# Query stage: other transfers and head-by-head weight splits at its start; slot attention: the two pair products issued side by side

### Which function is being tuned?

```python
# cross attention, 16 heads; hidden_q is layernorm(x)
q_hk = (hidden_q @ Wq.T).reshape(Bv, Sv, H, K)
q_big = jnp.einsum('bshk,hkq->bshq', q_hk, w_kc_q)
q_big = _apply_rope(q_big, sin_q[None, :, None, :], cos_q[None, :, None, :])
kv_r = _apply_rope(kv_c, sin_k[None], cos_k[None])
q_r = jnp.einsum('bshq,hqr->bhsr', q_big, W_qr)
k_r = jnp.einsum('bld,hdr->bhlr', kv_r, W_kr)
...
# slot attention, one step of each scan over time (hk and hv are the states)
hk = hk * g_t[:, :, None, :] + k_t[..., None] * p_t[:, :, None, :]
ok = jnp.einsum('bhk,bhkm->bhm', q_t, hk)
...
hv = hv * g_t[..., None] + p_t[..., None] * v_t[:, :, None, :]
ov = jnp.einsum('bhm,bhmv->bhv', softmax(ok), hv)
```

### Which lines change?

In the query stage x comes in two transfers of two tiles, on two queues, in place of four on one; the norm's statistics and rstd are computed two tiles at a time. The tables for the queries are issued by SyncE right behind the first piece of wq, those for the keys behind the fold weights, and no longer by ScalarE after x has landed. Of the first piece of wq, ScalarE and VectorE split heads 0 and 1 ahead of the rows; heads 2 and 3 are split after them, their low halves on GpSimd. The Gelu of a bias moves from the start into step 4. In slot attention the second product writes the other half of pair_ps, and the first product of the next unit moves from between z and the turn of the slots to the end of the step, right ahead of the second product.

```diff
--- before.py
+++ after.py
@@ -113,8 +113,8 @@
         query_ps = [ps(f"query_ps{n}", [P, ROWS]) for n in range(2)]
         tile_ps = q_ps + query_ps
 
-        x_loaded = [sem(f"q_x_loaded{i}") for i in range(NT)]
-        ident_loaded, rotation_loaded = sem("q_ident_loaded"), sem("q_rotation_loaded")
+        x_loaded = [sem(f"q_x_loaded{r}") for r in range(2)]
+        ident_loaded, rotation_loaded, k_rotation_loaded = sem("q_ident_loaded"), sem("q_rotation_loaded"), sem("q_k_rotation_loaded")
         wq_loaded, wkq_loaded = ([sem(f"q_{n}_loaded{k}") for k in range(PIECES)] for n in ("wq", "wkq"))
         raw_loaded = [sem(f"q_raw_loaded{k}") for k in range(3)]
         names = ("g_loaded", "o_loaded", "omap_folded", "rows_ready", "rows_turned", "xt_high_ready", "xt_low_ready",
@@ -127,6 +127,7 @@
 
 
         FOLD_AT = (-1, 0)
+        GELU_AT = 4
         FA = NP // len(FOLD_AT)
 
         own = range(1, H, 2)
@@ -155,11 +156,11 @@
         def over_batches(table):
             return table.unsqueeze(2).to_broadcast([QC, 2, B, S])
 
+        x_tiles = w["x"].rearrange("b s d -> (b s) d").rearrange("(i p) d -> p i d", p=P)
+
         @block.sync
         def _(sp):
-            tiles = w["x"].rearrange("b s d -> (b s) d").rearrange("(i p) d -> i p d", p=P)
-            for i in range(NT):
-                sp.dma_start(x_sb[:, i, :], tiles[i]).then_inc(x_loaded[i], 16)
+            sp.dma_start(x_sb[:, 0:2, :], x_tiles[:, 0:2, :]).then_inc(x_loaded[0], 16)
 
             def load_wq(k):
                 until(sp, s["wq_low_ready"], HG * (k - 1))
@@ -170,9 +171,13 @@
                 sp.dma_start(wkq_raw[k % 2], w["wkq"][k]).then_inc(wkq_loaded[k], 16)
 
             load_wq(0)
+            for n in ("cos_q", "sin_q"):
+                sp.dma_start(rotation[n][:], w[n]).then_inc(rotation_loaded, 16)
             load_wkq(0)
             load_wq(1)
             sp.dma_start(fold_w[:, 0:NP * (CQ + CD)], w["fold"]).then_inc(s["g_loaded"], 16)
+            for n in ("cos_k", "sin_k"):
+                sp.dma_start(rotation[n][:], w[n]).then_inc(k_rotation_loaded, 16)
             for k in range(2):
                 half = slice(k * B // KB // 2, (k + 1) * B // KB // 2)
                 sp.dma_start(raw[:, half, :, :, :].rearrange("p n b c d -> p n (b c d)"), w["ctx"][:, half, :]).then_inc(raw_loaded[k], 16)
@@ -187,26 +192,29 @@
             load_wq(3)
             load_wkq(3)
             sp.wait_ge(s["o_loaded"], 32)
+            sp.wait_ge(rotation_loaded, 32)
+            sp.wait_ge(k_rotation_loaded, 32)
 
         @block.scalar
         def _(act):
             act.dma_start(ident[:, :], w["ident"]).then_inc(ident_loaded, 16)
+            act.dma_start(x_sb[:, 2:4, :], x_tiles[:, 2:4, :]).then_inc(x_loaded[1], 16)
             act.dma_start(e_sb["b1"][:, :], w["b1"]).then_inc(s["b1_loaded"], 16)
-            act.wait_ge(x_loaded[NT - 1], 16)
-            for n, to in rotation.items():
-                act.dma_start(to[:], w[n]).then_inc(rotation_loaded, 16)
-
-            act.wait_ge(s["b1_loaded"], 16)
-            act.activation(e_sb["gelu_b1"][:, :], e_sb["b1"][:, 1:CH], ACT.Gelu)
 
             act.wait_ge(wq_loaded[0], 16)
-            act.activation(wq[0][:, 0, :, :], wq_raw[0], ACT.Copy).then_inc(s["wq_high_ready"], HG)
+            for h in range(2):
+                act.activation(head_weights(h, 0), raw_weights(h), ACT.Copy).then_inc(s["wq_high_ready"], 1)
             for i in range(NT):
                 act.wait_ge(s["rows_turned"], i + 1)
                 act.activation(xt[0][:, :, i * P:(i + 1) * P], tile_ps[i][:, 0:D].rearrange("p (c r) -> p c r", c=DC),
                                ACT.Copy).then_inc(s["xt_high_ready"], 1)
+            for h in range(2, HG):
+                act.activation(head_weights(h, 0), raw_weights(h), ACT.Copy).then_inc(s["wq_high_ready"], 1)
 
             def step(t, at):
+                if t == GELU_AT:
+                    act.wait_ge(s["b1_loaded"], 16)
+                    act.activation(e_sb["gelu_b1"][:, :], e_sb["b1"][:, 1:CH], ACT.Gelu)
                 if at(3) is not None:
                     h = at(3)
                     act.wait_ge(s["q_done"], h + 1)
@@ -245,9 +253,14 @@
         def _(pool):
             pool.memset(minus_half[:, :], -0.5).then_inc(s["power_ready"], 1)
             pool.wait_ge(s["power_ready"], 1)
-            pool.wait_ge(s["eps_added"], 1)
-            pool.tensor_tensor(rstd[:, :], moments[:, :, 1], minus_half[:, :], ALU.pow).then_inc(s["rstd_done"], 1)
-            pool.wait_ge(rotation_loaded, 16 * len(rotation))
+            for r in range(2):
+                pool.wait_ge(s["eps_added"], r + 1)
+                pool.tensor_tensor(rstd[:, 2 * r:2 * r + 2], moments[:, 2 * r:2 * r + 2, 1], minus_half[:, 0:2], ALU.pow).then_inc(s["rstd_done"], 1)
+            for h in range(2, HG):
+                pool.wait_ge(s["wq_high_ready"], h + 1)
+                pool.wait_ge(s["wq_low_ready"], h)
+                pool.tensor_tensor(head_weights(h, 1), raw_weights(h), head_weights(h, 0).bitcast(F32), ALU.subtract).then_inc(s["wq_low_ready"], 1)
+            pool.wait_ge(rotation_loaded, 32)
 
             def step(t, at):
                 if at(1) is not None and at(1) not in own:
@@ -260,6 +273,7 @@
                     pool.wait_ge(s["wq_high_ready"], h + 1)
                     pool.tensor_tensor(head_weights(h, 1), raw_weights(h), head_weights(h, 0).bitcast(F32), ALU.subtract).then_inc(s["wq_low_ready"], 1)
                 if t in keys_at:
+                    pool.wait_ge(k_rotation_loaded, 32)
                     piece = keys_at[t]
                     pool.wait_ge(raw_loaded[min(piece // (B // KB // 2), 2)], 16)
                     rotate_keys(pool, s, raw, turning, rotation, keys, piece, list(keys_at).index(t))
@@ -344,26 +358,28 @@
 
         @block.vector
         def _(dve):
+            for r in range(2):
+                dve.wait_ge(x_loaded[r], 16)
+                for i in (2 * r, 2 * r + 1):
+                    dve.bn_stats(stats[:, i, :], x_sb[:, i, :]).then_inc(s["stats_done"], 1)
+                dve.wait_ge(s["stats_done"], 2 * r + 2)
+                for i in (2 * r, 2 * r + 1):
+                    dve.bn_aggr(moments[:, i, :], stats[:, i, :]).then_inc(s["moments_ready"], 1)
+                dve.wait_ge(s["moments_ready"], 2 * r + 2)
+                dve.tensor_scalar(moments[:, 2 * r:2 * r + 2, 1], moments[:, 2 * r:2 * r + 2, 1], EPS, None, ALU.add).then_inc(s["eps_added"], 1)
             for i in range(NT):
-                dve.wait_ge(x_loaded[i], 16)
-                dve.bn_stats(stats[:, i, :], x_sb[:, i, :]).then_inc(s["stats_done"], 1)
-            dve.wait_ge(s["stats_done"], NT)
-            for i in range(NT):
-                dve.bn_aggr(moments[:, i, :], stats[:, i, :]).then_inc(s["moments_ready"], 1)
-            dve.wait_ge(s["moments_ready"], NT)
-            dve.tensor_scalar(moments[:, :, 1], moments[:, :, 1], EPS, None, ALU.add).then_inc(s["eps_added"], 1)
-            dve.wait_ge(s["rstd_done"], 1)
-            for i in range(NT):
+                dve.wait_ge(s["rstd_done"], i // 2 + 1)
                 dve.tensor_scalar(rows[:, i, :], x_sb[:, i, :], moments[:, i, 0:1], rstd[:, i:i + 1], ALU.subtract, ALU.mult).then_inc(s["rows_ready"], 1)
 
 
-            dve.wait_ge(s["wq_high_ready"], HG)
-            dve.tensor_tensor(wq[1][:, 0, :, :], wq_raw[0], wq[0][:, 0, :, :].bitcast(F32), ALU.subtract).then_inc(s["wq_low_ready"], HG)
+            for h in range(2):
+                dve.wait_ge(s["wq_high_ready"], h + 1)
+                dve.tensor_tensor(head_weights(h, 1), raw_weights(h), head_weights(h, 0).bitcast(F32), ALU.subtract).then_inc(s["wq_low_ready"], 1)
             for i in range(NT):
                 dve.wait_ge(s["xt_high_ready"], i + 1)
                 high, low = (half[:, :, i * P:(i + 1) * P] for half in xt)
                 dve.tensor_tensor(low, tile_ps[i][:, 0:D].rearrange("p (c r) -> p c r", c=DC), high.bitcast(F32), ALU.subtract).then_inc(s["xt_low_ready"], 1)
-            dve.wait_ge(rotation_loaded, 16 * len(rotation))
+            dve.wait_ge(rotation_loaded, 32)
 
             def step(t, at):
                 if at(1) is not None:
@@ -916,14 +932,27 @@
 
             def second_product(u):
                 pe.wait_ge(s["prob_t_ready"], u + 1)
-                pe.wait_ge(s["first_ready"], upto(u + 2))
                 until(pe, s["second_ready"], u)
+                until(pe, s["first_ready"], upto(u + 2))
                 for j in range(2):
                     for e in range(2):
                         a = e * M
-                        last = pe.matmul(pair_ps[:, e, j * P:(j + 1) * P], slots_t[u % 2][a:a + M, j, :], prob_t[a:a + M, j, :],
+                        last = pe.matmul(pair_ps[:, e, (2 + j) * P:(3 + j) * P], slots_t[u % 2][a:a + M, j, :], prob_t[a:a + M, j, :],
                                          start=True, stop=True)
```

(28 more changed lines are left out.)

### What did one profiled run look like?

The page is one execution under the profiler, slowest core; times in us unless marked ns, Lnnn a source line. Parts: engine busy times, 40 slices in busy tenths (PEclk is TensorE's granted clock), DMA queues, the critical chain, the costliest instruction groups (busy, mean ns, idle before and its releaser), DMA issues. The chain is left out here.

```text
span 439.1 us, 7940 instructions; the slowest of 8 cores (434.1 to 439.1 us)
## 1 busy us (share of the span) xinstructions
PE 398.7 (91%) x2701; PEld 309.8 (71%) x2701; DVE 269.7 (61%) x576; ACT 207.9 (47%) x584; POOL 185.9 (42%) x252
## 2 busy tenths in 40 slices
PE   4999999877999999888999999999999977979996
PEld 4764444235777767577889889999999865747984
DVE  2365778744756575523777777777777787526232
ACT  0454444245665655414455565556555544226431
POOL 1068779721385855102644654464444442120000
PEclk9799999995999999999999999999999999989999
DMA  6938100006600000013000500040012000000001
GB/s 180 278 128 275 38 1 0 0 1 224 240 2 1 2 2 1 0 54 163 1 0 2 216 1 1 2 175 0 1 41 87 1 1 0 2 1 1 0 1 48
DMA packets 6474, 23.91 MB, mean 54 GB/s; under 512 B 2075, under 2 KB 3876, under 8 KB 5412
## 3 DMA queue, kind: packets, MB, share of 16 engines
q1 hardware_dynamic: 5636, 23.03, 15.4%
q10 hardware_dynamic: 800, 0.39, 0.3%
HBM read 22.89 MB, written 0.52 MB: 53 GB/s over the span
## 5 line engine op out<-in xcount | busy, mean ns | idle before, releaser
L896 POOL TENSOR_TENSOR group_low<-staging,group_high 128x512 fp32r<-128x512 f32 (+1 forms) x18 | 33.2, 1858 | 37.5 <-ACT group_high L1164 37.5
L303 PE MATMUL q_big_ps<-q_q_full,staging 128*96 128x512 f32 x64 | 30.9, 606 | 3.3 <-DVE q_straight L392 3.3
L592 ACT ACTIVATE a_weights<-a_score_ps,a_peak 128x257 f32<-128x257 f32 x64 | 29.9, 483 | 0.9 <-DVE a_peak L688 0.9
L633 POOL TENSOR_TENSOR a_left_over<-keys,a_weights 128x128 f32<-128x128 f32 x32 | 13.0, 406 | 40.8 <-ACT a_weights L592 40.7
L70 PE MATMUL s_vg_ps<-group_low,rows_high 128*128 128x512 f32 x64 | 28.0, 438 | 1.9 <-ACT s_values L1130 1.8
L392 DVE TENSOR_TENSOR q_straight<-q_big_ps,q_crossed 96x512 f32<-96x512 f32 x32 | 20.5, 679 | 14.5 <-POOL q_crossed L256 14.4
L1095 ACT ACTIVATE s_prob<-s_ok 128x256 f32<-128x256 f32 x16 | 6.7, 418 | 47.1 <-DVE s_ok L1225 47.1
L1266 DVE RECIPROCAL s_inv_z<-s_s_ps 128x256 f32<-128x256 f32 x16 | 28.0, 1749 | 0.0
L377 DVE TENSOR_TENSOR q_big_ps<-q_big_ps,cos_q 96x1024 f32<-96x1024 f32 x16 | 19.5, 1221 | 9.6 <-DMA sin_q<-in_sin_q 8.1
L72 PE MATMUL s_vg_ps<-group_high,rows_high 128*128 128x512 f32 x64 | 25.3, 396 | 0.0
L256 POOL TENSOR_TENSOR q_crossed<-q_crossed,sin_q 96x1024 f32<-96x1024 f32 x8 | 18.8, 2353 | 15.2 <-DMA sin_q<-in_sin_q 12.9
(11 more groups left out here) (263 smaller groups left out, 1227.0 us busy)
## 6 DMA issues: line engine op xcount, KB each, us to landing
staging<-in_slot_w SPq DMA_DIRECT2D x4, 2304.0 KB, 11.1
staging<-in_wq SPq DMA_DIRECT2D x4, 512.0 KB, 8.1
fold_w<-in_xwo_t SPq DMA_DIRECT2D x1, 2048.0 KB, 10.2
staging<-in_ffn_a SPq DMA_DIRECT2D x1, 1856.0 KB, 8.1
staging<-in_wkq SPq DMA_DIRECT2D x4, 384.0 KB, 7.9
staging<-in_ffn_b SPq DMA_DIRECT2D x1, 1344.0 KB, 5.9
fold_w<-in_fold SPq DMA_DIRECT2D x1, 1024.0 KB, 11.8
staging<-in_ctx SPq DMA_DIRECT2D x2, 512.0 KB, 15.2
```

The costliest lines, as they stand in the source:

```text
L303: last = pe.matmul(big_ps[h % 2][0:QC, c, :], wkq_raw[k % 2][:, j, c * QC:(c + 1) * QC], q_full[h % 2][:, :], start=True, stop=True)
L592: last = act.activation(weights[u % NW][:, e, 0:L], score_ps[:, j, e, 0:L], ACT.Exp, bias=peak[:, u % NS, e:e + 1], accum_out=total[:, u % ...
L896: pool.tensor_tensor(low, part_of(staging[m % 2], part), high.bitcast(F32), ALU.subtract).then_inc(low_ready[part], 1)
```

### What were the times without the change?

| what | value |
|---|---|
| time, median of 3 runs | 439.45 us (438.78 to 456.14) |
| the profiled execution | 441.25 us; span of its slowest core 439.1 us |
| spans of the 8 cores | 434.1 to 439.1 us |
| PE / DVE / ACT / POOL busy | 398.7 / 269.7 / 207.9 / 185.9 us |
| first piece of wq: issue, and time to landing | 2.58 us, 7.4 us |
| first issue of the tables cos_k, sin_k, cos_q, sin_q | 8.73 us |
| granted TensorE clock, 3.4 to 8.6 us / 11.4 to 17.2 us | 1.00 / 0.50 |

### Faster or slower?

New time over old: 1.0264, so slower.

The changed kernel took 452.25 us (median of 6, 449.98 to 455.2), the kernel before 442.35 us in the same comparison (438.78 to 462.5). The ratio is 1.0264, with a 95% interval of 1.0166 to 1.0363, so 2.6% slower where 1.7% faster was forecast. A time measured for a kernel is here the median of all its executions, while a ratio is formed without those that one slowed die made longer. In all six executions of the changed kernel at least two of the four pairs of cores ran TensorE at a reduced clock, so this first ratio still sets such executions against ones of the kernel before without it. In a later repeat the same kernel had executions at the full clock, and these measured 0.9917 (0.9891 to 0.9943) of before.

The account below looks back on a forecast made before the run. TensorE was taken to bound both the query stage and slot attention, so 439.45 - 3.8 (first product) - 0.3 (query tables) - 3.3 (slot attention) = 432.0 us, in the range 427.5 to 437.0 us.

Parts of the forecast that it names:

- rows sooner, near 6 us: Query stage start: two transfers on two queues bring the last rows of x some 2.5 us sooner, near 6 us.
- First product near 12 us, 3.8 us gained: Query stage start: first real product near 12 us, before at 15.82; splits, row copies and last low half add about 3.
- The weights came near 9 us: Query stage start: first piece of wq, issued about 1.4 us sooner, becomes the limit, near 9 us instead of near 10.0.
- Tables early but worth next to nothing: Query tables: VectorE's 8.06 us idle wait for them shortens, but TensorE was busy meanwhile, so only 0.3 us is counted.
- Slot attention, 3.3 us: Slot attention: moving the first pair product saves about 0.2 us per unit, in 16 units 3.3 us.
- One entry and one exit of the 64-partition products: Slot attention: one entry and one exit of the 64-partition form go away per unit, about 0.2 us.
- The strongest way to the other side (Gelu, GpSimd's splits, key tables, late copies), 441 us: Step 4's Gelu table load and GpSimd splits delay rotations and key tables; moved pair product waits for copies: 441 us.
- the 4.1 us forecast for the start and the tables: Query stage: 3.8 us from the earlier first product plus 0.3 us from the earlier query tables.

### Why was the prediction wrong?

**The main cause: the clock, which the prediction did not speak of.** It took the time of the kernel before and subtracted what TensorE's order of work would save, as if the clock stayed what it had been; a reduced clock had no term in the sum. In the first measurement all six executions of the changed kernel had two to four of the four pairs of cores at a reduced clock. In the profiled one cores 4 to 7 were granted 0.81 of the full 2.4 GHz from about 22 to about 180 us, and ended at 447.2 us (median), where cores 0 to 3 of the same execution, without it, ended at 431.6 us. These 15.6 us turn a gain into the measured 2.6% of loss. In a repeat the same kernel, unedited, took 0.9917 of the time of before in the executions without it. The Trainium skill, in "TensorE: Matmul & The Clock Gate", section "Seeing it yourself", tells of a peak-current limiter that takes a whole die to 13/16 of the clock, within some 5 to 20 us of a third core of it starting dense matmuls. The 0.81 agrees, and the delay does not contradict it: the first product of the heads ran at 13.3 to 14.2 us on the slowed cores, the fall came at about 22 us. Two things do not agree. The runs show it by pairs of cores (in one execution 446.9 and 450.1 us on cores 0 and 1, but 431.4 and 433.7 us on cores 2 and 3 of the same die). And all eight cores had the same load (cores 0 to 3 ran their first product at 13.3 to 14.8 us), yet 61 of the 98 executions with recorded clocks, over all kernels, do not show it.

**Is it the change's doing? That was not shown.** The kernel before has it too: 4 of 16, 4 of 11 and 5 of 11 executions on three chips. On the last two of these chips the unedited changed kernel ran beside it and had it in 5 of 7 and 3 of 7. Three ways in which the start might bring the reduced clock on were tried. The new start by itself had it in 1 of 6 executions on one chip and 3 of 7 on another. With TensorE's idle time at the start of the kernel before filled by transposes, at a full clock and nearly without a gap, it was absent in 10 of 10. With the 28 transposes at the start of the changed kernel left out it remained, in 3 of 7. Summed over all, the changed kernel had it in 14 of 20 and the kernel before in 13 of 38 executions with recorded clocks, but 6 of the 14 are from the first measurement, where only the times of the kernel before are on record: two of its six, 456.14 and 462.5 us, were as long as executions with it. Without the first measurement it is 8 of 14 against 9 of 22, too close to tell apart. Whether the change raises the share, and why all six of the first measurement had it, stays open.

**The step that failed apart from the clock: rows sooner, near 6 us.** Two transfers on two queues were to bring the last rows 2.5 us sooner. They came later: at 9.43 us, where they had come at 8.73 us, on core 0, and at 8.8 us, where they had come at 7.4 us, in the mean of the eight cores. On four of the eight cores the kernel before had them by 6.4 us already; the 8.73 us from which the step was reckoned was that of a late core. On the slowest core the second transfer of x, 256 KB on its new queue, issued at 1.18 us, took 8.0 us to land, and the first transfer of x 3.9 us. The first weight piece, 512 KB, issued at 1.22 us, was under way with the second transfer; on core 0 it was there by 9.24 us. The account that fits is that x no longer went ahead of the weights but shared the transfers with them; no run put x back on one queue, or changed the size of its transfers, with the rest left alone, so it is argued and not shown. The Trainium skill, in "DMA: Bandwidth & Descriptors", section "Queues, rings and completion order", says that each DMA engine takes turns between the queues that have work for it; the two landings side by side agree with that.

**First product near 12 us, 3.8 us gained: missed by its size, because of the rows.** It runs at 14.77 us in place of 15.82 us on core 0, and at 13.81 in place of 15.05 us in the mean of the eight cores: 1.2 us. In four other executions with the new start the mean was 14.3 to 14.6 us, in one other with the old start 14.9 us, so 1.2 us is rather the upper end. The weights came near 9 us, as forecast, and from the first row copy to the first product passed 3.0 us on core 0 (11.76 to 14.77 us), also as forecast. But ScalarE had split its two heads by then and waited 1.80 us for the turned rows. From the last rows to the first product passed 5.34 us in place of 7.09 us on core 0, so the new order of splits saved 1.75 us, of which the late rows took 0.7. The product behind it, with wkq, starts 1.2 us earlier in the mean of the cores in a repeat too (18.7 and 17.5 us). What is gained does carry on through the query stage, which keeps its length (66.2 against 66.8 us). With the new start alone and the slot attention as before, the kernel measured 0.9965 (0.9909 to 1.002) on one chip and 0.9987 (0.9955 to 1.002) on another: 1.5 and 0.6 us less, neither clear of nothing.

**Tables early but worth next to nothing: the traces agree.** VectorE's wait for the sine table is gone and its first product with the cosines starts 3.2 us earlier (20.65 against 23.82 us on core 0). TensorE was busy 19.84 of 20 us from 20 to 40 us before, and 20.00 after, so it had little to gain there. No run moved the tables alone.

**Slot attention, 3.3 us: right in size, though not in each term.** One entry and one exit of the 64-partition products go away per unit, as forecast. At the place looked at a unit became shorter by 0.34 us (10.84 to 10.50), not by 0.2: 0.09 at the entry (the product ahead held TensorE for 0.21 and now for 0.12 us), 0.20 at the two blocks (1.09 us together where they took 0.64 and 0.65), the rest elsewhere. But not every unit gained. From the first head product of one unit to that of the next, on core 0 in an execution at the full clock, nine of the fifteen distances became shorter by 0.33 to 0.38 us and one by 0.72 us (9.78 to 9.06), while four stayed within 0.1 us of before (10.90 and 10.95, 10.78 and 10.81 us among them) and the last grew from 7.04 to 7.35 us. Together that is 3.6 us (3.0 us if one counts to the very last head product, 154.1 to 151.1), or 0.24 us per unit. It is near the 0.2 forecast by luck: the typical gain was larger, and some units had none. What the units that did not gain wait for was not traced. At the end this half by itself gave 0.9919 (0.9896 to 0.9941), or 3.6 us. The Trainium skill, in "TensorEngine Tiling (Array Packing)", section "Key Properties", says that a change of the tiling mode drains the engine; the 0.09 us that vanish where the 64-partition products no longer follow agree.

**The strongest way to the other side (Gelu, GpSimd's splits, key tables, late copies), 441 us: not what happened.** The heads of the query stage take 66.2 us in place of 66.8, and TensorE is busy 39.92 of 40 us in slot attention. From 40 to 60 us it is busy 18.93 of 20 us, where it was 19.43, so a wait of some half a microsecond may be there, but the stage as a whole did not grow.

**What is left without the clock.** In the repeats the executions of the changed kernel without a reduced clock took 436.46 to 438.1 us: all but one above 437.0 us, the upper end of the range, and none near 432.0. On the chip where the ratio was 0.9917 the gain was about 3.7 us, half of the forecast 7.4: the slot attention half by itself gave 3.6 us, and the 4.1 us forecast for the start and the tables came to 1.5 us or less.

### What carries over to other kernels?

Read spans and clocks core by core before reading any line: where the same program ends at 431.6 us on one die and 447.2 us on the other, the median of the slowest core says little about the edit. A kernel like this one, with TensorE busy 398.7 of 439.1 us on core 0, needs the kernel before beside it in many executions: it had a reduced clock itself in 13 of 38. Read the start on every core, too: the last rows, worked on at 8.73 us on core 0, came at 5.4 to 9.5 us on the eight cores. Put small products of the same contraction size next to each other: here it took 3% off most units (10.84 to 10.50 us at one place). Splitting a load over two queues need not make it sooner when a larger transfer is issued beside it: here its last part came 1.4 us later in the mean of the cores (8.8 against 7.4 us).

### What was not expected of the hardware?

The reduced clock comes by pairs of cores; in the profiled execution it lasted from about 22 to about 180 us and cost 15.6 us. It ended while the load went on (on core 7 TensorE was busy 17.47 of 20 us from 180 to 200 us, and 39.77 of 40 us from 240 to 280 us). Seven executions show a deeper form, with means of 0.80 to 0.86 on some cores: 492.2 and 475.6 us of the kernel before, 491.9 and 489.0 us of the kernel with the new start alone, 487.0 us of the whole change, 486.6 us of the whole change with TensorE's gaps filled, 470.4 us of the whole change without the 28 transposes. And these 28 transposes, which keep TensorE busy from 3.4 us on, were nearly worthless in the changed kernel: without them, the executions without a reduced clock took 437.14 to 438.52 us, with them 436.46 to 438.1 us on two other chips.
